# A state-space scan whose B and C rows reach all partitions by DMA, with part of the feeds on GpSimd

## The diff under test

The selector matmuls, the three-part split of B and C and ScalarE's copies of C go. The float32 rows of B and C (with dt, 40 rows) are copied from PSUM to `x_low` by one VectorE copy for each sequence, stored by DMA to a small tensor in DRAM, and read back by DMAs that spread a pair of rows to all 128 partitions: 512 KB for each pair of B, as much for each pair of C, all issued in order by one queue into two rings of four places. A place of the B ring is refilled once pair c - 4 is fed, one of the C ring once it is weighed. ScalarE copies delta * u to two PSUM banks, and VectorE's feeds from pair 1 on read it from there and B from the ring. GpSimd makes the second feed of five pairs (1, 2, 3, 4, 6) in each layer of 16 states and of two pairs (1, 2) in the layer of 8 states. The last pair's C is copied by ScalarE to the PSUM banks that delta * u held. For the room of the rings, weights and work tiles of the stages before L2 are allocated in a scope of their own that is closed when stage L2 begins.

```diff
@@ -294,11 +294,11 @@
         skip_w = sb(f"{name}_skip_w", [P, H, P])
         u, sz, delta, du = (sb(f"{name}_{k}", [P, H, T]) for k in ("u", "sz", "delta", "du"))
         y = delta
-        bc = sb(f"{name}_bc", [96, T], BF16)
-        mid = sb(f"{name}_mid", [96, BATCH, SEQ], BF16)
-        dt_low = sb(f"{name}_dt_low", [R, BATCH, SEQ])
+        RING = 4
+        b_ring, c_ring = (sb(f"{name}_{k}_ring", [P, RING, 2, T]) for k in "bc")
+        x_low = sb(f"{name}_x_low", [32 + R, T])
+        rows = C.rows[name]
         hs, inp = (sb(f"{name}_{k}", [P, 2, H, 2, T]) for k in ("hs", "inp"))
-        cb = sb(f"{name}_cb", [P, 2, 2, T])
         def room(t, *shape):
@@ -309,21 +309,18 @@
             return flat.rearrange(f"p ({pattern}) -> p {pattern}", **dict(zip(names, shape)))
         tap_rows, tap_w = room(hs[:, 1, 0, 0], K, P), room(hs[:, 1, 0, 1], K, P)
-        sq, rstd, rest = room(cb[:, 0, 0], BATCH, SEQ), room(cb[:, 0, 1], BATCH, SEQ), room(cb[0:96, 1, 0], BATCH, SEQ)
+        sq, rstd = room(c_ring[:, 0, 0], BATCH, SEQ), room(c_ring[:, 0, 1], BATCH, SEQ)
         conv, prod = room(hs[:, 0, 0], BATCH, H, SEQ), room(hs[:, 0, 1], K, SEQ)
         mag, pos = room(inp[:, 1, 0], BATCH, H, SEQ), room(inp[:, 1, 1], BATCH, H, SEQ)
         banks = ps(f"{name}_bank", [P, 8, 512])
         bank = banks[:].rearrange("p (b c) t -> p b c t", b=BATCH)
-        y_ps, o_ps, rank_ps = banks[:, 4:6, :], banks[:, 0, :], banks[:, 7, :]
+        du_ps, y_ps, o_ps, rank_ps = banks[:, 0:2, :], banks[:, 4:6, :], banks[:, 2, :], banks[:, 7, :]
         dA = [banks[:, 2:4, :], banks[:, 6:8, :]]
-        def b_ps(c, s):
-            return banks[:, s if c == 0 else 0, :]
-        def c_ps(c, s):
-            return banks[:, s if c == CS[-1] else 1, :]
+        POOL_FEEDS = {1: (0, 0), 2: (0, 1), 3: (1, 1), 4: (2, 1), 6: (4, 1)} if N == 16 else {1: (0, 0), 2: (0, 1)}
         def cen_ps(b):
             return bank[:, b, 0, :SEQ]
...
@@ -351,8 +348,9 @@
         centered, varied, x_made = marks("centered", BS), marks("varied", BS), marks("x_made", BS)
         projected, dt_made = marks("projected", IN), marks("dt_made", halves)
         states = [(c, s) for c in CS for s in range(2)]
-        b_made, c_made, y_summed, outs = marks("b_made", states), marks("c_made", states), marks("y_summed", steps[:-1]), \
-            marks("outs", [0])
+        y_summed, outs = marks("y_summed", steps[:-1]), marks("outs", [0])
+        x_copied, rows_out = marks("x_copied", BS), sem(f"{name}_rows_out")
+        b_in, c_in = ([sem(f"{name}_{k}_in{n}") for n in range(RING)] for k in "bc")
         rank_done = sem(f"{name}_rank_done")
         squared, var_logged, rooted = marks("squared", BS), marks("var_logged", BS), marks("rooted", BS)
...
@@ -383,9 +379,30 @@
             if stage is not None:
                 C.wait_weights(eng, stage)
+        def wait_fed(eng, c):
+            if c in POOL_FEEDS:
+                eng.wait_ge(fed.sem, fed.at((c, 0)))
+                eng.wait_ge(pool_fed.sem, pool_fed.at(c))
+            else:
+                eng.wait_ge(fed.sem, fed.at((c, 1)))
         @block.sync
         def _(sp):
             sp.dma_start(tap_rows[:], C.dram[f"{name}_tap_rows"]).then_inc(rows_in, 16)
+            for b in BS:
+                sp.wait_ge(x_copied.sem, x_copied.at(b))
+                sp.dma_start(rows[0:2 * N, seq(b)], x_low[0:2 * N, seq(b)]).then_inc(rows_out, 16)
+            sp.wait_ge(rows_out, 16 * BATCH)
+            for c in CS:
+                if c >= RING:
+                    wait_fed(sp, c - RING)
+                sp.dma_start(b_ring[:, c % RING], rows[2 * c:2 * c + 2, :].unsqueeze(0).to_broadcast([P, 2, T]))\
+                    .then_inc(b_in[c % RING], 16)
+                if c >= RING:
+                    sp.wait_ge(weighed.sem, weighed.at((c - RING, H - 1)))
+                sp.dma_start(c_ring[:, c % RING], rows[N + 2 * c:N + 2 * c + 2, :].unsqueeze(0).to_broadcast([P, 2, T]))\
+                    .then_inc(c_in[c % RING], 16)
         @block.tensor
         def _(pe):
@@ -421,31 +438,12 @@
                     mm = nc.tensor.matmul(x_ps(b), xp_w[:, h, :], u[:, h, seq(b)], start=h == b, stop=h != b)
                 mm.then_inc(x_made.sem, x_made.step(b))
             for b in BS:
-                pe.wait_ge(lowed.sem, lowed.at(b))
+                pe.wait_ge(x_copied.sem, x_copied.at(b))
                 pe.wait_ge(z_read, H * (b + 1))
                 for h in HS:
-                    nc.tensor.matmul(dt_ps(b, h), dt_w[:, h, :], dt_low[:, b, :], start=True, stop=True)\
+                    nc.tensor.matmul(dt_ps(b, h), dt_w[:, h, :], x_low[:, seq(b)], start=True, stop=True)\
                         .then_inc(dt_made.sem, dt_made.step((b, h)))
-            def make_b(c, s):
-                if c:
-                    pe.wait_ge(fed.sem, fed.at((c, 0) if s else (c - 1, 1)))
-                nc.tensor.matmul(b_ps(c, s), sel[:, 2 * c + s, :], bc[:], start=True, stop=True)\
-                    .then_inc(b_made.sem, b_made.step((c, s)))
-            def make_c(c, s):
-                if c == 0 and s == 0:
-                    pe.wait_ge(fed.sem, fed.at((0, 1)))
-                elif c == CS[-1] and s == 0:
-                    pe.wait_ge(fed.sem, fed.at((c, 1)))
-                elif c < CS[-1]:
-                    pe.wait_ge(c_copied.sem, c_copied.at((c, 0) if s else (c - 1, 1)))
-                else:
-                    pe.wait_ge(c_copied.sem, c_copied.at((c - 1, 1)))
-                nc.tensor.matmul(c_ps(c, s), sel[:, N + 2 * c + s, :], bc[:], start=True, stop=True)\
-                    .then_inc(c_made.sem, c_made.step((c, s)))
             def add_up(c, h):
                 pe.wait_ge(weighed.sem, weighed.at((c, h)))
@@ -455,30 +453,10 @@
                 mm.then_inc(y_summed.sem, y_summed.step((c, h)))
-            pe.wait_ge(parted.sem, parted.at(1))
-            pe.wait_ge(lasted.sem, lasted.at(1))
-            pe.wait_ge(positive.sem, positive.at((1, H - 1)))
-            make_b(0, 0)
-            make_b(0, 1)
             for h in HS:
                 nc.tensor.matmul(y_ps[:, h, :], skip_w[:, h, :], u[:, h, :], start=True, stop=False)
-            make_c(0, 0)
-            make_b(1, 0)
-            make_c(0, 1)
-            for c in CS:
-                if c + 1 in CS:
-                    make_b(c + 1, 1)
-                    if c + 1 != CS[-1]:
-                        make_c(c + 1, 0)
-                if c:
-                    add_up(c - 1, 1)
-                if c + 2 in CS:
-                    make_b(c + 2, 0)
-                    make_c(c + 1, 1)
-                elif c + 1 in CS:
-                    make_c(c + 1, 0)
-                    make_c(c + 1, 1)
-                add_up(c, 0)
+            for step in steps[:-1]:
+                add_up(*step)
             for h in (1, 0):
                 pe.wait_ge(gated.sem, gated.at(h))
                 mm = nc.tensor.matmul(o_ps[:], out_w[:, h, :], y[:, h, :], start=h == 1, stop=h == 0)
@@ -567,28 +545,19 @@
                                              ACT.Exp, scale=decay[:, h, 2 * c + s:2 * c + s + 1])
                 a.then_inc(decayed.sem, decayed.step((c, h)))
-            def copy_c(c, s):
-                act.wait_ge(c_made.sem, c_made.at((c, s)))
-                if c >= 2 and s == 0:
-                    act.wait_ge(weighed.sem, weighed.at((c - 2, H - 1)))
-                nc.scalar.activation(cb[:, c % 2, s, :], c_ps(c, s), ACT.Copy).then_inc(c_copied.sem, c_copied.step((c, s)))
             act.wait_ge(summed.sem, summed.at(1))
             act.wait_ge(rated, 1)
             act.wait_ge(zeroed, 1)
             decays(0, 0)
-            copy_c(0, 0)
+            act.wait_ge(multiplied.sem, multiplied.at(1))
+            nc.scalar.activation(du_ps[:], du[:], ACT.Copy).then_inc(du_copied, 1)
             decays(0, 1)
-            copy_c(0, 1)
-            for c in CS[1:]:
-                if c == CS[-1]:
-                    decays(c, 0)
-                    copy_c(c, 0)
-                else:
-                    copy_c(c, 0)
-                    decays(c, 0)
-                copy_c(c, 1)
-                decays(c, 1)
+            for step in steps[2:]:
+                decays(*step)
+            c = CS[-1]
+            act.wait_ge(c_in[c % RING], 16 * (c // RING + 1))
+            wait_fed(act, c)
+            nc.scalar.activation(du_ps[:], c_ring[:, c % RING], ACT.Copy).then_inc(c_copied, 1)
         @block.vector
         def _(dve):
@@ -633,19 +602,9 @@
                 v.tensor_scalar(decay[:], decay[:], -1.0, None, ALU.mult).then_inc(rated, 1)
             def low(b):
                 dve.wait_ge(x_made.sem, x_made.at(b))
-                v.tensor_copy(dt_low[:, b, :], x_ps(b, 96, R)).then_inc(lowed.sem, lowed.step(b))
-                v.tensor_copy(bc[:, seq(b)], x_ps(b, 0, 96)).then_inc(highed.sem, highed.step(b))
-            def parts(b):
-                dve.wait_ge(highed.sem, highed.at(b))
```

(105 more changed lines are left out.)

## The program it belongs to

```python
xz = x @ in_w                                   # 128 -> 512: u and z, 256 channels each
u, z = jnp.split(xz, 2, axis=-1)
u = silu(conv_b + sum(pad(u)[:, k:k + L] * conv_w[:, k] for k in range(4)))
proj = u @ xp_w                                 # dt (8), B (N), C (N) for every token
delta = softplus(proj_dt @ dt_w + dt_b)         # 256 channels
A = -exp(A_log)                                 # plus a low-rank term in the layer of 8 states
for t in range(L):                              # h: 256 channels x N states
    h = exp(delta[t] * A) * h + (delta[t] * u[t]) * B[t]
    y[t] = sum_n h[:, n] * C[t, n]
y = (y + u * D) * silu(z)
out = y @ out_w
...
L2_attn: d_inner 256, N = 8, one layer;  L3_attn: d_inner 256, N = 16, four layers
```

## The kernel as it stood

| what | value |
| --- | --- |
| time, median of 3 runs | 874.85 us (874.25 to 880.1) |
| the profiled execution: its time, its span | 877.27 us, 875.4 us on the slowest core |
| spans of the eight cores | 868.4 to 875.4 us |
| busy over the span: VectorE, TensorE, ScalarE, GpSimd | 639.8, 564.2, 385.0, 316.1 us |
| loop over states, first feed to gate of half 0, a layer of 16 states | 490.29 to 549.92 us |
| loop over states, the same, the layer of 8 states | 299.85 to 331.71 us |
| moved by DMA, by fortieths of the span (21.9 us each) | 73, 265, 226, 94 GB/s in the first four, under 14 after |

### Its profile

The page is one execution under the profiler, slowest core; times in us unless marked ns, Lnnn a source line. Parts: engine busy times, 40 slices in busy tenths (PEclk is TensorE's granted clock), DMA queues, the critical chain, the costliest instruction groups (busy, mean ns, idle before and its releaser), DMA issues. The chain is left out here.

```text
span 875.4 us, 7936 instructions; the slowest of 8 cores (868.4 to 875.4 us)
## 1 busy us (share of the span) xinstructions
PE 564.2 (64%) x2269; PEld 301.2 (34%) x2269; DVE 639.8 (73%) x987; ACT 385.0 (44%) x856; POOL 316.1 (36%) x201
## 2 busy tenths in 40 slices
PE   4000000489874778987877677777776768888886
PEld 2000000255553425763224222422242224465365
DVE  3998998335555795658996899699969974744853
ACT  4300000254642643337554654555375536736852
POOL 0344200013421170002764267246525635722840
PEclk8555555596995789997899699879978997999999
DMA  3982000000000000000000000000000000000000
GB/s 73 265 226 94 0 0 3 1 1 1 1 1 12 0 1 0 1 13 0 0 1 12 0 0 1 13 0 1 0 12 1 0 1 0 1 2 0 1 1 13
DMA packets 14159, 16.53 MB, mean 19 GB/s; under 512 B 7370, under 2 KB 10404, under 8 KB 13604
## 3 DMA queue, kind: packets, MB, share of 16 engines
q1 hardware_dynamic: 13108, 15.86, 6.8%
q10 hardware_dynamic: 1008, 0.17, 0.1%
HBM read 15.68 MB, written 0.26 MB: 18 GB/s over the span
## 5 line engine op out<-in xcount | busy, mean ns | idle before, releaser
L755 POOL TENSOR_TENSOR m_hs<-m_hs,m_cb 128x1024 f32<-128x1024 f32 x67 | 157.5, 2353 | 110.7 <-DVE m_hs L697 109.6
L453 PE MATMUL m_bank<-m_hs,w_c_ident 128*128 128x512 f32 x268 | 140.3, 648 | 42.7 <-POOL m_hs L755 42.7
L697 DVE TENSOR_TENSOR_SCAN m_hs<-m_bank,m_inp 128x1024 f32<-128x1024 f32 x72 | 163.2, 2278 | 0.0
L566 ACT ACTIVATE m_bank<-m_delta,m_decay 128x510 f32<-128x510 f32 x144 | 93.4, 681 | 52.5 <-DVE m_hs L697 42.9
L2146 PE MATMUL p_tps<-w_c_ident,p_h 128*32 128x128 f32 x4 | 1.0, 414 | 144.0 <-DVE p_h L2216 144.0
L688 DVE TENSOR_TENSOR m_inp<-m_bank,m_du 128x1024 f32<-128x1024 f32 x72 | 86.9, 1213 | 7.2 <-PE m_bank L435 4.4
L453 PEld LDWEIGHTS m_bank<-m_hs,w_c_ident 128*128 128x128 f32 x268 | 48.3, 199 | 113.3 <-POOL m_hs L755 77.7
L574 ACT ACTIVATE m_cb<-m_bank 128x512 f32<-128x512 f32 x72 | 42.4, 596 | 60.5 <-PE m_bank L447 40.3
L2140 ACT ACTIVATE p_ht<-p_tps 32x512 f32<-32x512 f32 x1 | 0.6, 587 | 130.1 <-PE p_tps L2146 130.1
L435 PE MATMUL m_bank<-m_bc,sel 96*128 96x512 bf16 x72 | 31.1, 447 | 32.1 <-DVE m_inp L688 18.1
L2146 PEld LDWEIGHTS p_tps<-w_c_ident,p_h 128*32 128x32 f32 x4 | 0.4, 128 | 145.1 <-DVE p_h L2216 145.0
(11 more groups left out here) (386 smaller groups left out, 1381.5 us busy)
## 6 DMA issues: line engine op xcount, KB each, us to landing
w_m_in_w<-in_m_in_w SPq DMA_DIRECT2D x5, 256.0 KB
m_hs<-in_m_tap_rows SPq DMA_DIRECT2D x5, 256.0 KB, 2.8
w_c_pos<-in_c_pos SPq DMA_DIRECT2D x1, 1024.0 KB
w_moe_gate<-in_moe_gate SPq DMA_DIRECT2D x1, 1024.0 KB
w_moe_up<-in_moe_up SPq DMA_DIRECT2D x1, 1024.0 KB
w_moe_down<-in_moe_down SPq DMA_DIRECT2D x1, 1024.0 KB
w_l_qkw<-in_l_qkw SPq DMA_DIRECT2D x2, 512.0 KB, 7.5
w_l_rw<-in_l_rw SPq DMA_DIRECT2D x2, 512.0 KB, 7.8
```

The costliest lines, as they stand in the source:

```text
L453: mm = nc.tensor.matmul(y_ps[:, h, :], C.ident[:], hs[:, c % 2, h, s, :], start=False, stop=c == CS[-1 - h] and s == 1)
L566: a = nc.scalar.activation(by_sequence(dA[h][:, s, :])[:, :, 1:], by_sequence(delta[:, h, :])[:, :, 1:], ACT.Exp, scale=decay[:, h, 2 * c ...
L697: nc.vector.tensor_tensor_scan(hs[:, c % 2, h].rearrange("p s t -> p (s t)"), dA[h].rearrange("p s t -> p (s t)"), inp[:, c % 2, h].rearra ...
L755: nc.gpsimd.tensor_tensor(hs[:, c % 2, h], hs[:, c % 2, h], cb[:, c % 2], ALU.mult)\
```

## A guess before measuring

VectorE was taken to bound the loop over states; about 7 us saved per layer of 16 states and 3 in that of 8, 31 us in all, gave 845 us, 832 to 863 in 8 cases of 10.

## On the chip

Faster: a run takes 2.7% less time than it did.

| what | before | after |
| --- | --- | --- |
| time, median of 5 runs | 874.85 us (874.25 to 880.1) | 855.54 us (851.1 to 877.35) |
| ratio, 95% interval | | 0.9727 (0.9688 to 0.9766), faster |
| profiled execution, slowest core | 875.4 us | 849.3 us (all cores 830.3 to 849.3) |
| busy: VectorE, TensorE, ScalarE, GpSimd | 639.8, 564.2, 385.0, 316.1 us | 602.5, 510.3, 350.1, 357.1 us |
| read from HBM | 15.68 MB | 53.27 MB |

The ratio leaves out runs in which one die was disturbed and the medians do not, so the gain is read from the ratio: 2.73% of 874.85 us, 24 us, which puts the changed kernel at 851 us.

The account below looks back on a forecast made before the run.

Parts of the forecast that it names:

- 22 feeds off VectorE: Loop over states: five feeds leave VectorE in each layer of 16 states, two in that of 8, 1.14 us each, 25 us.
- VectorE's wait for a selector matmul, five loops: Loop over states: VectorE's wait of 1.13 us before the second pair goes, five times, about 5 us.
- starts of the loops: Small store and first 512 KB load take 6 to 7 us, about as softplus and delta*u; gain at most 1 us a layer.
- The sum itself: A layer of 16 states saves about 7 us, the one of 8 states about 3: 31 us in all.
- 3.4 us between two products of GpSimd: Loop over states: GpSimd's 2.35 us product comes once in about 3.4 us, so GpSimd has slack.
- The length of a loop without waits: Layer of 16 states: 53 us for GpSimd (20 times 2.35 us, some 4 before, about 2 after), the same for VectorE.
- The DMA rate: In the loop DMA must bring 1 MB per pair in 6.6 us, 160 GB/s, under the 265 GB/s seen at the start.
- The prediction's strongest way to a slower kernel: Spreading DMAs of all eight cores get only some 120 GB/s, 8 MB take about 68 us a layer, time about 910 us.
- TensorE's clock was low for longer in the loop: Loop over states: TensorE's sums, 2.1 us a step, fit, but its clock may stay low longer with less to do.

## Looking back

### Why the prediction was right, and which terms of it missed

**What made the kernel faster is the 22 feeds that moved from VectorE to GpSimd.** VectorE bounded the loop over states, each feed cost it 1.14 us (493.77 to 494.91 in its timeline before), and GpSimd stood idle for 110.7 us before its products. With all feeds put back on VectorE, and the DMA rings and all else of the change kept, the kernel took 0.9998 of the time before (0.9961 to 1.0035), against 0.9727 with them on GpSimd; the loop of a layer of 16 states went from between 53.0 and 54.8 us back to 58.7. This rules out the rival that the selector matmuls, the splits and ScalarE's copies had been what was paid for: without them and with all feeds on VectorE nothing is gained.

**Term by term the forecast was less exact than its total.** It added up to 31 us. The slowest core of the profiled executions gained 26.1 us, made up as follows:

| term | forecast, us | slowest core, us |
| --- | --- | --- |
| 22 feeds off VectorE | 25 | 24.9 |
| VectorE's wait for a selector matmul, five loops | 5 | 3.4 |
| waits and delays inside the loops | 0 | -4.2 |
| starts of the loops | 0 to +5 | -4.6 |
| starts of three layers | none | +3.7 |
| the rest of the kernel | none | +2.9 |

Here the first row compares loops in which VectorE does not wait: 58.71 us with all feeds put back on VectorE (31.25 in the layer of 8 states) and 53.06 in the changed kernel (28.99). The second row is what the loops of the kernel before had beyond 58.71 and 31.25, the third what those of the changed kernel's slowest core have beyond 53.06 and 28.99. It missed in part because the wait of 1.13 us was read in one layer and counted five times; in the next layer it is 0.70 us, and without the matmuls the loops fell from 59.6 and 59.2 us to 58.7, by 0.9 and 0.5.

The sum itself had rounded 59.6 less 53 up to 7 us a layer, and two of the four loops before took 59.2. The prediction also read 3.4 us between two products of GpSimd from their group, whose row gives 4.0 ((157.5 + 110.7) over 67, the idle time at the loops' starts included); 3.4 is the distance of VectorE's scans, and the sum uses neither. That the total came near is in part luck: 6.6 us that nobody forecast hide most of the 8.8 us lost in and at the start of the loops.

**The length of a loop without waits was forecast rightly.** The prediction gave 20 GpSimd operations of 2.35 us plus some 4 us before and 2 us behind them, 53 us a layer, and the same for VectorE. Measured were 53.06 us in the loops without a wait, which is VectorE's work alone, and 53.1 to 54.8 on the slowest core. In one of its loops GpSimd starts 4.7 us after the first feed, runs from 488.10 to 534.54 without a gap of note, and VectorE's last scan ends at 534.11. TensorE's last sum for half 0, 2.0 us long, then ends at 536.6, 0.9 us before the gate that needs it (537.45). One more feed would cost GpSimd 2.35 us and take 1.14 off VectorE, more than these 0.9 us; by this estimate it would not help, but no run tried it.

**The step that missed is the start of the loop.** The prediction put the small store and the first load at 6 to 7 us, called that as long as softplus and delta*u took, and let the removed splits give up to 1 us. But the change shortened that work too, from 6.97 us to 5.94 us after the last copy of the small rows, and in 29 of the 40 loops of the eight cores VectorE then waits for the DMA path. The time from that copy to the issue of the first load is 1.4 us at best and 3.8 at worst, from there to the first feed 4.1 to 6.7 us:

| core | 0 | 1 | 2 | 3 | 4 | 5 | 6 | 7 |
| --- | --- | --- | --- | --- | --- | --- | --- | --- |
| waits for the first B in five layers, us | 2.5 | 9.8 | 0.8 | 10.0 | 1.3 | 8.3 | 3.3 | 12.2 |
| span of the core, us | 835.7 | 849.3 | 837.3 | 847.1 | 830.3 | 844.5 | 839.9 | 848.7 |

The four cores that wait 8 us or more are the four slowest, and the slowest core is the time. The mean core gained 29.5 us, close to the 31 us of the forecast, the slowest 26.1. Loading B ahead of need, from data that was there already, took the waits to nothing on all cores and the kernel to 842.8 us, 0.9626 (0.9611 to 0.9642). So late B costs about 9 us of 851, where the prediction had the start of the loops give up to 1 us a layer. In that run GpSimd starts 2.4 us after the first feed instead of 3.3 to 5.1, and the loops of 16 states take 53.4 us on average instead of 53.7.

**A part of these waits goes with the layer and not with the core.** From the last copy to the issue of the first load, which stands behind the landing of the store, the eight cores take:

| layer | 8 states | 1st of 16 | 2nd | 3rd | 4th |
| --- | --- | --- | --- | --- | --- |
| copy to issue, us | 1.4 to 1.5 | 1.5 to 2.7 | 1.5 to 3.3 | 2.4 to 3.8 | 1.5 |

In all six variants of the changed kernel that were run, as in the kernel itself, the second store of the last layer landed 1.4 to 1.5 us after its issue on every core, and that of the third layer of 16 states 2.2 us at the least. The program does the same in these layers and stores to another tensor in DRAM in each. On the slowest core of the changed kernel, what the stores took beyond 1.5 us makes 3.9 of the 9.8 us of waits. What makes these stores slow, where their tensors lie in DRAM for one, wasn't tried.

**The DMA rate sufficed for the loop, and fewer bytes did not shorten the waits.** The loop needed 160 GB/s and the prediction took 265 for what can be had. The changed kernel reaches more, though on core 3 only after the first feed of a loop (the last three columns are TensorE's granted clock, the DMA share and GB/s):

```profile
555.00:558.00 3.00, 0.00 (x0) 0.00 (x0) 0.30 (x1) 3.00 (x5) 0.00 (x0) 0.75 0.82 134
558.00:561.00 3.00, 0.00 (x0) 0.00 (x0) 2.32 (x2) 0.07 (x1) 0.00 (x0) 0.50 0.94 295
561.00:564.00 3.00, 0.00 (x0) 0.00 (x0) 2.97 (x3) 0.60 (x1) 1.37 (x1) 0.50 1.04 419
```

The prediction's strongest way to a slower kernel, some 120 GB/s a core for all loads, did not come: on the slowest core the first 13 us of a loop ran at 336 and 280 GB/s (483 to 496, shown below).

With every load cut to half its bytes, the waits of up to 4.2 us stayed and so did the time (0.9715 against 0.9727, intervals overlapping). The rates suggest why. A partition's share of a load is one packet of 4 KB. At 134 GB/s and 0.82 of 16 engines a packet takes about 400 ns by estimate (16 x 0.82 x 4,096 bytes over 134 GB/s), at 419 GB/s and 1.04 about 163 ns. With half the bytes a packet is 2 KB, and in a slow start of core 3 the engines were busy for 0.84 at 68 GB/s, again about 400 ns a packet. So in these two slow starts a packet took some 400 ns, whatever its size. What makes it slow on some cores and not on others is only partly known: with the first load sent alone, the time from its issue to the first feed was under 4.6 us in 33 of 40 loops instead of 18, and still up to 5.9 in the others; with B read from another tensor it was up to 6.0 us. What the other cores' loads add, the strongest rival left, wasn't tried.

**TensorE's clock was low for longer in the loop, as the prediction thought possible, and cost little there.** Before and after, on the slowest core (columns: window, its length, busy time of TensorE, weight load, VectorE, ScalarE and GpSimd, granted clock, DMA share, GB/s):

```profile
490.00:496.00 6.00, 4.51 (x8) 0.78 (x6) 4.84 (x5) 3.16 (x6) 0.00 (x0) 0.50 0.00 0
496.00:504.00 8.00, 5.60 (x10) 1.94 (x10) 7.90 (x6) 3.92 (x7) 4.70 (x2) 0.55 0.00 0
504.00:550.00 46.00, 34.23 (x79) 10.82 (x78) 45.26 (x30) 22.40 (x36) 30.56 (x13) 1.00 0.00 1
```

```profile
483.00:490.00 7.00, 0.00 (x0) 0.00 (x0) 6.59 (x5) 1.39 (x3) 1.90 (x1) 0.50 0.99 336
490.00:496.00 6.00, 3.19 (x4) 1.17 (x4) 5.87 (x4) 2.30 (x4) 6.00 (x4) 0.50 0.73 280
496.00:500.00 4.00, 2.84 (x6) 0.94 (x6) 3.87 (x3) 1.61 (x3) 4.00 (x3) 0.85 0.43 97
500.00:504.00 4.00, 1.72 (x4) 0.41 (x3) 3.87 (x3) 2.38 (x4) 4.00 (x2) 1.00 0.44 167
504.00:508.00 4.00, 3.65 (x5) 1.70 (x6) 2.46 (x3) 1.52 (x3) 4.00 (x3) 0.57 0.65 195
508.00:538.00 30.00, 21.82 (x45) 7.45 (x44) 29.46 (x19) 10.05 (x15) 26.34 (x12) 1.00 0.19 62
```

With the selector matmuls gone TensorE has nothing to do for the first 7 us of the loop. After the first feed its clock is at the lower level, 1.2 GHz (0.50), for 13 us before (490.3 to 496, and 7.2 us of the next 8 by the mean of 0.55). After, it is there for about 14 us (483.4 to 496, and 1.2 us of the next 4 by the mean of 0.85), rises, and falls once more, for about 3.4 us (0.57 over 504 to 508), after TensorE had sat idle for 2.63 us. In that second stretch two sums take 5.21 us, where one takes 1.98 at the upper level, and VectorE's scan waits 1.54 us for a sum (507.98 in its timeline):

```profile
499.73 1.98 PE L451 MATMUL m_bank<-m_hs,w_c_ident 128*128 128x512 f32 x4 [0.33 <-POOL m_hs L725]
504.35 5.21 PE L451 MATMUL m_bank<-m_hs,w_c_ident 128*128 128x512 f32 x8 [2.63 <-POOL m_hs L725]
```

Such waits add up to 3.3 us on this core.

**A gain nobody forecast came at the start of a layer, and it is TensorE's clock again.** On the slowest core the kernel before took 13.9 us from the end of a layer to the last copy of the small rows ahead of the last two layers, the changed one 12.0. A stretch with the input projections in it, in the kernel before (core 2, then core 3) and after (core 2), with the same columns:

```profile
637.00:640.00 3.00, 1.42 (x4) 1.20 (x5) 2.23 (x4) 2.35 (x6) 2.58 (x3) 0.81 0.00 0
640.00:643.00 3.00, 3.00 (x10) 2.37 (x10) 2.50 (x6) 2.13 (x7) 1.38 (x3) 0.62 0.00 0
...
553.00:556.00 3.00, 3.00 (x15) 2.64 (x15) 2.47 (x6) 2.63 (x8) 2.17 (x4) 1.00 0.00 0
```

```profile
606.40:609.40 3.00, 1.86 (x7) 1.36 (x8) 2.89 (x6) 2.84 (x6) 2.23 (x3) 1.00 0.01 3
609.40:612.40 3.00, 3.00 (x15) 2.66 (x14) 2.48 (x7) 2.56 (x8) 2.22 (x4) 1.00 0.00 0
```

The granted clock of core 2 falls to 0.81 and 0.62 before and stays at 1.00 after, and TensorE finishes 10 matmul records instead of 15 in 3 us. The kernel before shows by itself what this costs: where its clock fell in a start, in 14 of the 24 starts ahead of the last three layers on the eight cores, the start took 13.4 to 13.9 us, and where it stayed at 1.00, as on core 3 above, 11.7 to 12.2. In the changed kernel it fell in one of 24, which took 13.5 us; the others took 11.8 to 12.0. In the kernel before, the projections also start later: VectorE's scaling of z takes 1.29 us there, beside GpSimd's product of taps, and 0.41 us where it is over before GpSimd starts. TensorE then waits 2.37 us for z instead of 1.49 (from the timelines of the same stretches). The late start is at most a part of it, though: in the kernel before a start with the scaling of 1.29 us and the clock at 1.00 took 12.2 us, and with all feeds back on VectorE one start took 13.7 us with a scaling of 0.41 us and a clock of 0.86 and 0.57,

```profile
554.00:557.00 3.00, 2.29 (x8) 1.64 (x9) 2.89 (x6) 2.63 (x6) 2.67 (x4) 0.86 0.03 3
557.00:560.00 3.00, 3.00 (x10) 2.41 (x8) 2.04 (x6) 2.05 (x6) 1.78 (x3) 0.57 0.00 0
```

and others of that kernel took 12.0. So the dip of the clock is worth 1.7 us of the 1.9. Why the kernel before met it in most starts and the changed one hardly ever wasn't tried; the cost of the loop starts and this gain, 4.6 and 3.7 us on the slowest core, nearly hide each other in the time alone.

### What to carry to other kernels

Give a saturated engine's work to an idle one even if it is twice as slow there, and count to where the two are level: 22 operations that cost VectorE 1.14 us each and GpSimd 2.35 made 2.7%. When spreading rows through DRAM replaces a matmul, set its fixed path (store, then first load) against the shortest other path to the same point after the change, not the one before, and look at every core, since the worst one is the time. Where VectorE and GpSimd share a loop, let VectorE read one of its two operands from PSUM.

### What the runs showed of the hardware that was not expected

- A `tensor_tensor` of VectorE with two operands in SBUF and a GpSimd operation that reads SBUF exclude each other for whole operations. With delta*u read from SBUF instead of PSUM, a feed of 1.2 us took up to 3.39 us beside GpSimd and 2.11 on average, GpSimd's feeds of 2.35 us took 3.21, and the kernel 1.0254 of the time before instead of 0.9727. The Trainium skill's page "SBUF — State Buffer", section "SBUF: two separate sides", states this: the port pair that the two engines share is an exclusive lock, taken for the whole instruction by whichever starts first. These rows agree with it.
- Full DMA engines moved very different amounts with the same packets of 4 KB. Two windows of one burst on core 2 of the changed kernel, 4 us apart (the last two columns are DMA share and GB/s), have a share of 1.00 at 195 GB/s and of 1.02 at 418. A high share therefore doesn't tell that the most is moved. The cause isn't shown.

```profile
545.50:548.50 3.00, 0.00 (x0) 0.00 (x0) 2.21 (x4) 2.17 (x4) 0.00 (x0) 1.00 1.00 195
549.50:552.50 3.00, 0.00 (x0) 0.00 (x0) 2.97 (x3) 0.40 (x1) 0.70 (x1) 0.51 1.02 418
```

- The same program's cores differ by up to 3.2 us in the wait for one load (0.8 us on core 2 and 4.0 us on core 7, in the third layer of 16 states). From the copy of the rows, through the store of at most 32 of them, to the issue of the first load it took from 1.4 to 3.8 us, and that went with the layer: 2.4 to 3.8 us on all cores in the third layer of 16 states, 1.5 us on all cores in the fourth.
